# The layout of the gates between the router and the experts: tile by tile, or expert by expert

**Profile.** One profiled execution on the slowest core, in us unless ns is written; L12 is line 12 of the kernel. 1 busy time (PEld: TensorE's weight loads), 2 busy tenths in 40 slices (PEclk: granted clock), 3 DMA queues, 4 the chain that ended last, 5 costly groups with the idle time before them and its releaser, 6 DMA issues.

```text
span 2232.5 us, 23751 instructions
## 1 busy us (share of the span) xinstructions
PE 1889.7 (85%) x8305; PEld 1065.8 (48%) x8324; DVE 1437.7 (64%) x2318; ACT 1330.7 (60%) x2118; POOL 533.2 (24%) x525
## 2 busy tenths in 40 slices
PE   8899999999999989899677777997677677777998
PEld 6687444444434437686223233784122222332686
DVE  6687554465445646786755563786899755653787
ACT  6698646465555558797355556555654545565554
POOL 1344000000000001444411113122499501113121
PEclk9899999999999999899779998998799868999899
DMA  2431000000000003321000000210000000000110
GB/s 72 81 76 51 15 17 17 0 17 17 17 0 17 9 10 57 69 69 44 1 1 1 1 1 1 72 34 0 9 4 30 1 1 1 1 1 1 48 57 19
DMA packets 60610, 52.39 MB, mean 23 GB/s; under 512 B 2336, under 2 KB 55968, under 8 KB 60512
## 3 DMA queue, kind: packets, MB, share of 16 engines
q1 hardware_dynamic: 60512, 51.12, 8.9%
HBM read 49.47 MB, written 1.64 MB: 23 GB/s over the span
## 4 chain that ended last, share of the span: by engine, by line
PE 54%; DVE 22%; ACT 15%; issue 5%; DMA 2%; POOL 1%; SPq 0%; ACTq 0%; DVEq 0%; POOLq 0%
PE ps L440 8%; PE ps L442 8%; PE ps L441 8%; PE ps L708 5%; DVE arena L1439 4%; PE ps L225 4%; DVE arena L1184 4%; PE ps L701 4%; PE ps L927 3%; ACT arena L1047 2%; PE ps L897 2%; ACT rstd L242 2%; ACT arena L997 2%; ACT rstd L238 2%; PE ps L886 2%
## 5 line engine op out<-in xcount | busy, mean ns | idle before, releaser
L548 DVE TENSOR_TENSOR hid_lo<-arena,hid_hi 128x512 fp32r<-128x512 f32 x384 | 340.0, 897 | 72.2 <-ACT arena L498 70.2
L1184 DVE TENSOR_REDUCE arena<-ps 128x1 f32<-128x512 f32 (+3 forms) x352 | 214.0, 639 | 90.2 <-PE ps L901 87.4
L526 POOL TENSOR_TENSOR w_lo<-wslot,w_hi 128x512 fp32r<-128x512 f32 x56 | 76.7, 1374 | 787.8 <-DVE w_hi L543 787.8
L1104 POOL TENSOR_SCALAR_AFFINE_SELECT arena<-arena 128x256 f32<-128x256 f32 x256 | 102.5, 406 | 465.4 <-ACT arena L1047 462.8
L440 PE MATMUL ps<-x_hi,w_hi 128*128 128x512 f32 x512 | 208.7, 408 | 2.9 <-POOL w_lo L526 2.2
L441 PE MATMUL ps<-x_lo,w_hi 128*128 128x512 f32 x512 | 205.5, 401 | 0.0
L442 PE MATMUL ps<-x_hi,w_lo 128*128 128x512 f32 x512 | 205.2, 401 | 0.0
L495 ACT ACTIVATE hid_hi<-ps,wslot 128x512 fp32r<-128x512 f32 x256 | 177.1, 692 | 44.9 <-PE ps L442 17.7
L1047 ACT ACTIVATE arena<-ps 128x1024 f32<-128x1024 f32 (+3 forms) x256 | 166.3, 705 | 46.6 <-PE ps L917 45.9
L897 PE MATMUL ps<-arena 128*128 128x128 bf16 (+3 forms) x498 | 134.2, 336 | 63.5 <-DVE arena L1184 35.8
L498 ACT ACTIVATE arena<-ps,wslot 128x512 f32<-128x512 f32 x256 | 175.1, 684 | 16.8 <-DVE hid_lo L548 16.8
(11 more groups left out here) (223 smaller groups left out, 3876.7 us busy)
## 6 DMA issues: line engine op xcount, KB each, us to landing
arena<-gates_dram SPq DMA_DIRECT2D x96, 256.0 KB, 5.1
wslot<-pack_a SPq DMA_DIRECT2D x16, 514.5 KB, 3.6
wslot<-pack_b SPq DMA_DIRECT2D x8, 901.5 KB, 4.6
wslot<-pack_c SPq DMA_DIRECT2D x8, 768.0 KB, 4.6
res<-x_in SPq DMA_DIRECT2D x4, 256.0 KB, 4.4
out_dram<-res SPq DMA_DIRECT2D x4, 256.0 KB, 2.8
bc_dram<-arena SPq DMA_DIRECT2D x1, 384.0 KB, 3.2
arena<-bc_dram SPq DMA_DIRECT2D x16, 24.0 KB
```

The costliest lines, as they stand in the source:

```text
L548: dve.tensor_tensor(hid_lo[item % 2][:, k, :], hid32[:, k, :], hid_hi[item % 2][:, k, :].bitcast(F32), ALU.subtract).then_inc(S["hid_ok"], 1)
L1184: dve.tensor_reduce(neg_max[:, i, heads[0]:heads[-1] + 1:step], ps[:, bank, 0:len(heads) * keys].rearrange("p (m k) -> p m k", k=keys), AX ...
```

**Timings so far.**

| | before |
|---|---|
| median of three runs | 2228.36 us |
| lowest and highest | 2226.25 us, 2234.08 us |
| the profiled execution's own time | 2234.25 us |
| its span in the profile | 2232.5 us |
| PE, DVE, ACT, POOL busy | 1889.7, 1437.7, 1330.7, 533.2 us |
| granted TensorE clock, mean | 0.929 of full speed |
| packets on the SyncE queue | 60512, 51.12 MB |
| gate broadcasts | 96 of 256.0 KB, 5.1 us from issue to landing (median) |
| weights of an expert, eight-expert stage | 16 of 514.5 KB, 3.6 us from issue to landing (median) |

**Computes.**

```python
x = x + 0.5 * _L0_ffn_ref(_layernorm(x), ...)     # eight experts
x = x + _L0_attn_ref(_layernorm(x), ...)          # eight layers of linear attention
x = x + 0.5 * _L0_ffn_ref(_layernorm(x), ...)     # eight experts
x = x + 0.5 * _L1_ffn_ref(_layernorm(x), ...)     # attention, then four experts
x = x + _L1_attn_ref(_layernorm(x), ...)          # state space scan
x = x + 0.5 * _L1_ffn_ref(_layernorm(x), ...)     # attention, then four experts

def _L0_ffn_ref(x, gate_w, w1, b1, w2, b2):
    probs = jax.nn.softmax(xt @ gate_w.T, axis=-1)
    top_w, top_i = jax.lax.top_k(probs, 2)
    top_w = top_w / (top_w.sum(axis=-1, keepdims=True) + 1e-09)
    h = jax.nn.gelu(jnp.einsum('td,ndh->tnh', xt, w1) + b1, approximate=False)
    out_all = jnp.einsum('tnh,nhd->tnd', h, w2) + b2
    sel = jnp.take_along_axis(out_all, top_i[:, :, None], axis=1)
    return (sel * top_w[:, :, None]).sum(axis=1)
```

**Patch.** The router's last operation writes the gates expert by expert in place of tile by tile: the 16 gates of an expert, one for each block of 128 tokens, lie side by side in the free axis. After the turn, the 16 rows of one expert are neighbours in DRAM, so the four rows that one broadcast reads are one run of 512 numbers. The broadcast is written as such, and the gate tile in SBUF is declared by tiles of 512 tokens in place of blocks of 128; its place and size stay.

```diff
-        gate_bc = view(17408, 2, TILES, P)
+        gate_bc = view(17408, 2, NB, SEQ)
...
-            out_g = tile3(7)
+            out_g = gates_view(experts).rearrange("p (e t) -> p t e", t=TILES)
...
-            rows = gates_dram[call, 0:TILES * experts, :].rearrange("(t e) p -> e t p", e=experts)
+            rows = gates_dram[call, 0:TILES * experts, :].rearrange("(e t) p -> e (t p)", t=TILES)
...
             def gates(e, t):
-                sp.dma_start(gate_bc[:, e % 2, TPB * t:TPB * t + TPB, :],
-                             rows[e, TPB * t:TPB * t + TPB].partition_broadcast(P)).then_inc(S[f"gate_in{e % 2}{t}"], 16)
+                sp.dma_start(gate_bc[:, e % 2, t, :],
+                             rows[e, SEQ * t:SEQ * t + SEQ].partition_broadcast(P)).then_inc(S[f"gate_in{e % 2}{t}"], 16)
...
-            g = gate_bc[:, s, TPB * t:TPB * t + TPB, :].rearrange("p a b -> p (a b)")
+            g = gate_bc[:, s, t, :]
```

**After the run.** Change in run time: -1.3%.

The changed kernel takes 2198.94 us (median of four runs, 2197.87 to 2201.69) against 2228.69 us for the kernel before (2226.25 to 2234.08). The ratio is 0.9865, with a 95% interval of 0.9845 to 0.9886: 29.75 us less.

What follows compares the result with a forecast made beforehand. Different engines bind different stages; where the change acts, a wait for weights behind gate broadcasts on the DMA queue. Eight-expert stages 13.5 and about 14.5 us, four-expert stages 1 us: 29 us less, giving 2200 us, range 2191 to 2212 us.

Steps and rivals of the forecast that it cites:

- The stall and its price: Eight-expert stages: VectorE's 12.41 us wait for the third expert's weights goes; worth 13.5 us, then about 14.5 us.
- the reason why the broadcasts were slow: Gate broadcasts: pieces grow from 512 B to 2 KB, a quarter as many, so each broadcast takes under 1.5 us.
- the backlog: DMA queue, eight-expert stage: eleven gate broadcasts take 23.55 us to issue, so the third expert's weights are issued only at 64.96 us.
- The term for one broadcast: Gate broadcasts: about 2.1 us each before, from 23.55 us for eleven; estimated under 1.5 us after.
- The small terms: Two four-expert stages, waiting 7.5 us for first gates: 1 us counted; strided gate write: nothing that counts.
- The strided write of the gates: Write of the gates, 128 elements once a stage: adds nothing that counts.
- the range: Forecast time of the whole kernel: 2191 to 2212 us around 2200 us.

**Why the prediction was right, and where its mechanism was wrong.**

- **The stall and its price were read rightly.** The forecast said that in each eight-expert stage VectorE stands over 12 us for the third expert's weights, that these are late because of the gate broadcasts ahead of them, and that 13.5 and about 14.5 us would go. Measured, the stretch around the stall went from 35.66 to 22.10 us in the first stage and from 36.53 to 22.11 us in the second: 13.56 and 14.42 us, together 27.98 of the 29.75 us between the medians. The price is more than the 12.41 us of the wait, because TensorE, which stood 8.58 us, worked at half clock after the stall: the granted clock was 0.50 from 74 to 86 us, where it is 1.00 from 62 to 84 us after the change, and its matmuls followed each other every 0.43 us at 1.2 GHz in place of 0.23 us at 2.4 GHz. One of the next gate products came 6.35 us after the one before it (85.14 to 91.49 us), where after the change it is 4.72 us (72.99 to 77.71 us). Taking the price from item to item caught that; taking the wait alone would have missed it. That the whole sum, 29 us, came within 1 us of the 29.75 us is luck: measured a second time, the same change gave 2233.32 - 2207.81 = 25.51 us.

- **The step that failed is the reason why the broadcasts were slow.** The forecast put the backlog down to the number of pieces: a quarter of them, so under 1.5 us in place of 2.1 us for one broadcast. The main cause is another one. Before the change the rows of one expert lay exactly 4,096 B apart in DRAM, and the broadcasts ran at 83 GB/s. With a spare row after every eight, so that the distance was 4,608 B, and the same 512 B pieces in the same order, they ran at 291 GB/s, the stall went in both stages, and the kernel took 0.9884 [0.9849, 0.9919] of the time before, against 0.9878 [0.9854, 0.9902] for the change itself on the same chip. With the new layout but again four pieces of 512 B, 2,048 B apart, and neighbouring broadcasts 512 B apart, they ran at 298 GB/s and the wait for weights was 1.8 us in all in place of 27.5 us. The change won because an expert's rows no longer lay 4,096 B apart; long pieces were not needed for it. That the change moved both at once is luck: by the forecast's reason the padded kernel, with as many pieces as before, would have gained nothing. Whether longer pieces at a distance of 4,096 B would have helped was not run. What they add at a good distance is not clear of the spread either: runs of 2 KB went at 400 and 312 GB/s in two runs of the changed kernel and at 288 GB/s where only the first two experts had them, pieces of 512 B at 291 and 298 GB/s. Nothing of that lies on the path, for at all of these rates the weights were issued as soon as the fourth gate product allowed it, between 61 and 64 us.

- **The term for one broadcast was mis-sized.** The forecast divided the 23.55 us that eleven issues took by eleven; that counted what had been issued, not what had been moved. At 83 GB/s a broadcast of 256 KB takes 262,144 B / 83 GB/s = 3.2 us, not 2.1 us, and at 400 GB/s it takes 0.66 us, well under the 1.5 us that the forecast allowed. The sum survived because it asked only whether the queue is empty in time.

- **The wait was only in part one of order in a queue.** The forecast spoke of weights behind a backlog on the queue. With the weights moved to ScalarE's own queue, and the slow broadcasts left on SyncE's, they were issued at 62.34 us and still taken up only at 77.55 us; in the second stage they took 11.1 us. The stalls shrank from 12.41 to 11.63 us and from 13.55 to 7.54 us, and the kernel took 0.997 [0.9954, 0.9986] of the time before. So most of the delay came from the slow broadcasts running beside the weights, whatever the queue. The Trainium skill, page "DMA: Bandwidth & Descriptors", section "Issuing engines are not separate DMA queues", says that transfers from several issuing engines run on the same 16 DMA engines and interleave; the trace of that run fits it, with 15.2 and 11.1 us from issue to use on the second queue, but does not show which engine carried which packet.

- **The small terms did not matter.** The forecast counted 1 us for the four-expert stages. Their wait for the first gates fell from 7.5 to 6.4 us, but no run shows that time came of it: with the padded scratch that wait was 7.4 us, and the kernel took no longer than the changed one beside it. The strided write of the gates, which the forecast put at nothing, takes 0.38 us in place of 0.29 us in each eight-expert stage.

- **What the range had to cover was the clock.** Measured a second time, the changed kernel took 2207.81 us against 2198.94 us, with the two eight-expert stages alike; in the profiles one stretch that is almost all attention took 389.8 us in place of 379.2 us, at another granted clock. So of the difference between two medians of this kernel some 10 us can be the clock's, and the 28 us are safer read from the stages than from the sum.

What makes a distance of 4,096 B slow stays open. While the slow broadcasts ran alone, packets kept the DMA engines busy for 0.46 of the time, against all of the time with the padded rows. From share and rate a piece of 512 B kept an engine for 45 ns, against 30 ns with the padded rows (an estimate: 0.46 or 1.07 of 16 engines, over 83 or 291 GB/s); that is far less than the factor of 3.5 in the rate, so most of the loss is time in which the engines carried no packet. The rates fit a memory that spreads neighbouring blocks of addresses over several parts, all rows of one expert falling on one part: 83 GB/s at 4,096 B, 159 GB/s at 2,048 B in the four-expert stages before, 273 to 298 GB/s where rows or neighbouring broadcasts start at other places. That is argued from the rates; no run looked at the parts.

**What to carry to other kernels.**

Before pieces are lengthened, look at the distance between them: in a table with eight rows of 512 B per block, reading one row of each block falls on one distance of 4 KB, and a spare row or an order that makes the rows neighbours gave the whole gain here. Read the rate while the transfers run, as the view by windows gives it, and compare it between stages that differ in one thing; the rates of 83 GB/s in an eight-expert stage and 159 GB/s in a four-expert stage, with pieces of one length, pointed to the distance in the trace of the kernel before. And price a stall from work item to work item, not by the wait alone: here a slower clock came behind it, and 12.41 us of waiting cost 13.56 us.

**What the runs showed of the hardware.**

- Pieces of 512 B, read by all partitions from one place, ran at 83 GB/s at a distance of 4,096 B and at 291 GB/s at 4,608 B. The Trainium skill, page "DMA: Bandwidth & Descriptors", section "Latency and other measured facts", tells of slow row pitches at large powers of two, from 512 KiB up, from partition to partition, with a padding of 4 KiB restoring the rate at 4 MiB, and calls the cause an inference. This case agrees in kind, at a distance of 4 KiB between the four pieces that every partition reads and with a padding of 512 B; the page's own distances were not run here.
- The same distance of 2,048 B inside a broadcast gave 159 GB/s where an expert's four broadcasts start 8,192 B apart and 273 GB/s where neighbouring ones start 512 B apart, both in a four-expert stage.
- A transfer of 514.5 KB that lands in 3.6 us when alone took 13.0 us behind the slow broadcasts, and on another queue beside them it was used 15.2 and 11.1 us after its issue. Its issue by SyncE took 3.51 us behind the slow broadcasts and 0.33 us without them.
- Two profiled executions of one kernel differed by 10.6 us in one stretch of 380 us, almost all attention, at a granted clock of 0.90 and 0.65 over the same 40 us.
